# Context projection in two row halves of TensorE, with a key pipeline two steps shorter

## What was changed

The 192 channels are contracted as three pieces of 64 rows. The lower 64 rows of TensorE hold the key projection and the upper 64 rows the value projection, each with its own copy of the context and its own PSUM bank, and their matmuls alternate. The copies are loaded by two DMAs a step, and the layer norm's columns by eight small DMAs. The projection of the latents stays as it was, but with keys and values in turn. Sums of squares, norms and key scaling now stand in the same step as the raw keys, so that keys are turned two steps after their projection and scored four steps after it (three and six before). At the end the loop's drain is reordered, and 26 idle matmuls are put into it.

```diff
+CK = 64
+NCK = DC // CK
...
-LATE = 4
+LATE = 3
...
-        ctxt = v(take(2 * 2 * PAIR, parts=CT), "p (s k n) -> p s k n", s=2, k=2)
-        wc = two(take(2 * 512, parts=CT))
+        ctxt = v(take(2 * NCK * PAIR), "p (s k n) -> p s k n", s=2, k=NCK)
+        wc = v(take(NCK * C), "p (k n) -> p k n", k=NCK)
...
+        lane = (slice(0, CK), slice(CK, P))
...
-                sp.dma_start(ctxt[:, s], cT[bass.ds(g, 1)].rearrange("g p k n -> p (g k) n")
-                             ).then_inc(sem(f"ctx_in{s}"), 16)
+                for half in lane:
+                    sp.dma_start(ctxt[half, s], cT[bass.ds(g, 1)].rearrange("g p k n -> p (g k) n")
+                                 ).then_inc(sem(f"ctx_in{s}"), 16)
...
-            sp.dma_start(wc_raw, v(wkvT, "(k p) n -> p k n", k=2)).then_inc(sem("wc_in"), 16)
-            sp.dma_start(colc, cols_ctx).then_inc(sem("wc_in"), 16)
+            for l, half in enumerate(lane):
+                sp.dma_start(wc_raw[half], v(wkvT, "(k p) n -> p k n", k=NCK)[:, :, l * C:(l + 1) * C]
+                             ).then_inc(sem("wc_in"), 16)
+            for half in lane:
+                at = half.start
+                sp.dma_start(colc[half, 0], cols_ctx[0:CK, 0:3]).then_inc(sem("wc_in"), 16)
+                sp.dma_start(colc[at:at + 32, 1], cols_ctx[CK:, 0:3]).then_inc(sem("wc_in"), 16)
+                sp.dma_start(colc[at + 32:at + CK, 1], cols_ctx[0:32, 1:4]).then_inc(sem("wc_in"), 16)
+                sp.dma_start(colc[half, 2], cols_ctx[32:, 1:4]).then_inc(sem("wc_in"), 16)
...
                 reload(g, g % 2)
+                if g >= 2:
+                    copy_high(g - 2)
             with sp.Fori(2, NCP // 2 - 1) as it:
                 for s in range(2):
                     reload(2 * it + s, s)
-                    copy_high(2 * it + s - 4)
-            for g in range(NCP - 6, NPAIR - LATE):
+                    copy_high(2 * it + s - 2)
+            for g in range(NCP - 4, NPAIR - LATE):
...
             def pool_step(g, s):
                 if not isinstance(g, int) or 1 <= g < NPAIR + 1:
                     value_low(g - 1, 1 - s)
-                if not isinstance(g, int) or 2 <= g < NPAIR + 2:
-                    low(g - 2, s)
-                if not isinstance(g, int) or 1 <= g < NPAIR + 1:
-                    scale_keys(g - 1, 1 - s)
+                    low(g - 1, 1 - s)
+                scale_keys(g, s)
...
-            low(last - 2, 0)
-            scale_keys(last - 1, 1)
+            low(last - 1, 1)
             value_low(last - 1, 1)
...
                     values(g, s)
-                if has(g - 2, NPAIR):
-                    high(g - 2, s)
+                    square(g, s)
+                if has(g - 1, NPAIR):
+                    high(g - 1, 1 - s)
                 if has(g, NPAIR):
-                    square(g, s)
+                    value_high(g, s)
                 if has(g + 1, NCP):
                     deviation(g + 1, 1 - s)
-                if has(g - 1, NPAIR):
-                    key_norm(g - 1, 1 - s)
-                if has(g - 4, NPAIR):
-                    store_keys(g - 4, s)
-                if has(g, NPAIR):
-                    value_high(g, s)
+                key_norm(g, s)
+                if has(g - 2, NPAIR):
+                    store_keys(g - 2, s)
...
+            link(dve.memset(cmean, 0.0))
+            for half in lane:
+                ins = dve.memset(cmean[half, half], 1.0 / DC)
+            link(ins)
             dve.wait_ge(sem("pool_consts"), 1)
-            dve.wait_ge(sem("wc_in"), 32)
-            for k in range(2):
-                ins = dve.tensor_scalar(wc[:, k], wc_raw[:, k], colc[:, k:k + 1], None, ALU.mult)
+            dve.wait_ge(sem("wc_in"), 160)
+            for k in range(NCK):
+                ins = dve.tensor_scalar(wc[:, k], wc_raw[:, k], colc[:, k, 0:1], None, ALU.mult)
...
+            link(dve.tensor_tensor(wc, wc, bank[7][:, 0:C].unsqueeze(1).to_broadcast([P, NCK, C]), ALU.subtract),
+                 "wprep_done")
...
-                dve.tensor_scalar(krm, ksd[:, s], RMS_EPS / RANGE, None, ALU.max).then_inc(sem("krm_done"), 1)
+                dve.tensor_reduce(krm, ksd[:, s], AX.X, ALU.max).then_inc(sem("krm_done"), 1)
...
-                if has(g - 1, NPAIR):
-                    sum_squares(g - 1, 1 - s)
+                sum_squares(g, s)
                 if has(g + 1, NCP):
                     ctx_aggr(g + 1, 1 - s)
-                if has(g - 1, NPAIR):
-                    key_scale(g - 1, 1 - s)
+                if has(g - 4, NPAIR):
+                    group_max(g - 4, g - 4, 6, s)
                 if has(g + 1, NCP):
                     ctx_rstd(g + 1, 1 - s)
-                if has(g - 6, NPAIR):
-                    group_max(g - 6, g - 6, 6, s)
+                key_scale(g, s)
...
-            sum_squares(last - 1, 1)
             latent_keys(last, 0)
-            key_scale(last - 1, 1)
-            first_max(last - 6)
             sum_squares(last, 0)
+            first_max(last - 4)
             key_scale(last, 0)
             last_scaled(last, 0)
+            late_copy(last - 2)
+            first_max(last - 3)
+            last_low(last, 0)
+            late_copy(last - 1)
+            first_max(last - 2)
             latent_values(last, 0)
-            first_max(last - 5)
-            late_copy(last - 3)
-            last_low(last, 0)
-            late_copy(last - 2)
-            first_max(last - 4)
-            late_copy(last - 1)
-            first_max(last - 3)
-            first_max(last - 2)
...
+            def in_lanes(dst, stationary, moving):
+
+                for k in range(NCK):
+                    for l, half in enumerate(lane):
+                        ins = pe.matmul(dst[l], stationary[half, k], moving[half, k], start=k == 0, stop=k == NCK - 1)
+                return ins
...
             def keys_values(g, s):
-                if isinstance(g, int) and g == NPAIR - 1:
-                    pe.wait_ge(sem("latent_weights_in"), 32)
-                    src, w = lnT, wl
-                else:
-                    pe.wait_ge(sem(f"ctx_in{s}"), 16 * (g - s) + 32)
-                    src, w = ctxt[:, s], wc
                 if not (isinstance(g, int) and g < 2):
                     pe.wait_ge(sem("kraw"), g - 1)
                     pe.wait_ge(sem("v_done"), g - 1)
+                pe.wait_ge(sem(f"ctx_in{s}"), 24 * (g - s) + 48)
                 for t in range(2):
-                    mine = [src[:, k, t * P:(t + 1) * P] for k in range(2)]
-                    product(bank[s][:, t * C:(t + 1) * C], mine, [w[:, k, 0:C] for k in range(2)])
-                    ins = product(bank[2 + s][:, t * C:(t + 1) * C], mine, [w[:, k, C:2 * C] for k in range(2)])
+                    ins = in_lanes((bank[s][:, t * C:(t + 1) * C], bank[2 + s][:, t * C:(t + 1) * C]),
+                                   ctxt[:, s, :, t * P:(t + 1) * P], wc)
                 ins.then_inc(sem("kv_mm"), 1)
+
+            def latent_keys_values(g, s):
+
+                pe.wait_ge(sem("kraw"), g - 1)
+                pe.wait_ge(sem("v_done"), g - 1)
+                pe.wait_ge(sem("latent_weights_in"), 32)
+                for l in range(2):
+                    for t in range(2):
+                        ins = product(bank[2 * l + s][:, t * C:(t + 1) * C],
+                                      [lnT[:, k, t * P:(t + 1) * P] for k in range(2)],
+                                      [wl[:, k, l * C:(l + 1) * C] for k in range(2)])
+                    ins.then_inc(sem("kv_mm"), 1)
...
-                if has(g - 3, NPAIR):
-                    turn_keys(g - 3, 1 - s)
-                if has(g - 6, NPAIR):
-                    first_scores(g - 6, s)
+                if has(g - 2, NPAIR):
+                    turn_keys(g - 2, s)
+                if has(g - 4, NPAIR):
+                    first_scores(g - 4, s)
...
             pe_step(NCP - 1, 1)
             last = NPAIR - 1
-            keys_values(last, 0)
-            for g in range(last - 3, last + 1):
-                turn_keys(g, g % 2)
-                first_scores(g - 3, (g - 3) % 2)
-            for g in range(last - 2, last + 1):
-                first_scores(g, g % 2)
+            latent_keys_values(last, 0)
+            turn_keys(last - 2, 0)
+            first_scores(last - 4, 0)
+            keep_clock(16, bank[1])
+            turn_keys(last - 1, 1)
+            first_scores(last - 3, 1)
+            keep_clock(4, bank[1])
+            first_scores(last - 2, 0)
+            turn_keys(last, 0)
+            first_scores(last - 1, 1)
+            keep_clock(6, bank[1])
+            first_scores(last, 0)
```

More of the change, by code:

```diff
@@ L131, in perceiver_layer @@
         lrw_sb = sb("lrw_sb", [P, 2])
-        small = sb("small", [P, 140])
+        small = sb("small", [P, 184])
         rt = sb("rt", [P, 232])
@@ L163, in wi_of @@
             return wi_res[:, e] if e < NRES else wi_late[:, e - NRES]
-        S = sb("S", [P, 13184])
```

(101 more changed lines are left out.)

## The computation

```python
xn = layernorm(x, ln_x_g, ln_x_b)            # context: 4096 x 192
ln = layernorm(latents, ln_l_g, ln_l_b)      # latents: 256 x 256
q = ln @ Wq.T
kv = jnp.concatenate([xn @ Wkv.T, ln @ Wlkv.T], axis=1)
k, v = (kv[..., :INNER], kv[..., INNER:])    # 256 channels each, 4 heads of 64
...
qn = rmsnorm(q, qn_g) * SCALE
kn = rmsnorm(k, kn_g)
attn = jnp.einsum('bhid,bhjd->bhij', qn, kn)
```

## Where the time went without the edit

| what | value |
|---|---|
| median of three timed runs | 305.89 us |
| the profiled execution: its own time, its span | 303.21 us, 301.4 us |
| mean granted TensorE clock | 0.972 of full speed |
| TensorE matmul busy | 259.0 us (86%) |
| VectorE (DVE) busy | 193.2 us (64%) |
| ScalarE (ACT) busy | 161.1 us (53%) |
| GpSimd (POOL) busy | 138.7 us (46%) |
| DMA | 37.70 MB, mean 125 GB/s |

### One profiled run, no edit

One profiled execution on the slowest core, in us unless ns is written; L12 is line 12 of the kernel. 1 busy time (PEld: TensorE's weight loads), 2 busy tenths in 40 slices (PEclk: granted clock), 3 DMA queues, 4 the chain that ended last, 5 costly groups with the idle time before them and its releaser, 6 DMA issues.

```text
span 301.4 us, 6406 instructions
## 1 busy us (share of the span) xinstructions
PE 259.0 (86%) x2093; PEld 194.6 (65%) x2093; DVE 193.2 (64%) x528; ACT 161.1 (53%) x345; POOL 138.7 (46%) x172
## 2 busy tenths in 40 slices
PE   1999799999993699889888896899786799999985
PEld 0578687877882389678787674678664554555652
DVE  2638676777779889999998653666544746522102
ACT  1153777888887689789787992121001314332311
POOL 2856677787788367566655782352011500000000
PEclk9999799999999789999999998899999979999999
DMA  7934224434514940180450804991000001366611
GB/s 202 337 99 111 58 68 124 138 93 119 139 36 123 393 183 3 23 275 3 135 163 2 276 22 129 381 411 77 0 0 2 0 0 12 130 198 227 233 42 35
DMA packets 30368, 37.70 MB, mean 125 GB/s; under 512 B 2244, under 2 KB 26436, under 8 KB 30212
## 3 DMA queue, kind: packets, MB, share of 16 engines
q1 hardware_dynamic: 28736, 34.87, 35.7%
q10 hardware_dynamic: 1608, 2.51, 2.7%
HBM read 35.38 MB, written 0.26 MB: 118 GB/s over the span
## 4 chain that ended last, share of the span: by engine, by line
PE 38%; DVE 26%; issue 7%; POOL 7%; ACT 5%; DVEq 1%; POOLq 0%; ACTq 0%
PE bank L1257 8%; PE bank L1634 6%; PE bank L1595 5%; DVE S L876 4%; PE bank L1392 3%; PE bank L1404 3%; DVE S L981 3%; PE bank L1393 3%; PE bank L1341 3%; POOL S L443 2%; POOL S L438 2%; PE bank L1406 2%; POOL R L449 1%; DVE small L865 1%; ACT S L650 1%
## 5 line engine op out<-in xcount | busy, mean ns | idle before, releaser
L1257 PE MATMUL bank<-S 96*128 96x256 f32 (+4 forms) x368 | 86.3, 388 | 5.0 <-DVE S L1030 1.8
L1257 PEld LDWEIGHTS bank<-S 96*128 96x128 f32 (+2 forms) x368 | 67.7, 190 | 18.7 <-ACT S L533 4.4
L650 ACT ACTIVATE S<-bank 128x512 f16<-128x512 f32 (+1 forms) x136 | 68.5, 621 | 10.7 <-PE bank L1393 10.5
L481 POOL TENSOR_TENSOR S<-S 128x256 f16<-128x256 f32 x68 | 51.8, 763 | 29.2 <-ACT S L650 18.3
L876 DVE TENSOR_REDUCE S<-bank 128x2 f32<-128x512 f32 (+1 forms) x68 | 46.2, 683 | 1.6 <-PE bank L1341 0.9
L981 DVE TENSOR_TENSOR S<-S 128x256 f16<-128x256 f32 x68 | 32.1, 475 | 8.4 <-PE bank L1406 4.4
L1392 PE MATMUL bank<-S,R 128*128 128x256 f16 x136 | 34.3, 279 | 1.6 <-ACT S L650 1.1
L1393 PE MATMUL bank<-S,R 128*128 128x256 f16 x136 | 34.1, 277 | 0.0
L1404 PE MATMUL bank<-R,S 128*128 128x129 f16 x272 | 32.5, 220 | 1.2 <-POOL S L481 0.9
L1406 PE MATMUL bank<-R,S 128*128 128x65 f16 x272 | 30.7, 192 | 0.0
L1341 PE MATMUL bank<-R,S 128*128 128x256 f16 (+1 forms) x136 | 27.3, 285 | 2.9 <-DVE S L876 2.5
(11 more groups left out here) (209 smaller groups left out, 412.2 us busy)
## 6 DMA issues: line engine op xcount, KB each, us to landing
R<-in_wo_dram SPq DMA_DIRECT2D x11, 1024.0 KB, 5.8
R<-in_wi_dram SPq DMA_DIRECT2D x6, 1024.0 KB, 12.6
wi_res<-in_wi_dram SPq DMA_DIRECT2D x5, 1024.0 KB, 7.5
S<-in_ctx_dram SPq DMA_DIRECT2D x16, 192.0 KB, 2.7
S<-in_ctxT_dram SPq DMA_DIRECT2D x16, 192.0 KB, 2.7
R<-R SPq DMA_DIRECT2D x13, 128.0 KB
rowv<-in_rows_dram ACTq DMA_DIRECT2D x1, 1280.5 KB, 9.8
S<-in_gates_dram SPq DMA_DIRECT2D x1, 768.0 KB, 4.6
```

The lines of the kernel that those rows point to most:

```text
L481: pool.tensor_tensor(p_lo[:, s, 0:T], prob[:, s, 0:T], p_hi[:, s, 0:T], ALU.subtract).then_inc(sem("plo0_done"), 1)
L650: ins = act.activation(dst[:, s], bank[s % 2], ACT.Exp, scale=1.0 / (RANGE * RANGE))
L1257: ins = pe.matmul(dst, lhsT[k], rhs[k], start=k == 0, stop=k == n - 1)
```

## Timing with the edit

Run time went up by 3.0%.

The changed kernel took 313.38 us (median of 4 runs, 311.51 to 315.45) against 305.86 us before. The ratio is 1.030, 95% interval 1.025 to 1.035: slower by 3%, on the other side of the forecast.

A forecast was written before the change was run, and what follows sets the result against it. The prediction took TensorE as the fullest engine of the projection loop, with ScalarE next. Step -8.5, drain -3, clock -1 and start +1.5 sum to -11, so 305.9 becomes 295 us, range 288 to 304.

The forecast's parts named there:

- the row halves overlap: In the projection on TensorE, paired 64-row instructions run side by side at 0.115 us each: 24 take 2.8 us, not 3.64.
- strongest way to the other side: In the projection, row halves don't overlap: 5.5 us replace 3.64, adding 28 us, some 334 us; chance of slower overall 0.12.
- ScalarE binds next: In the projection loop, once TensorE's step falls to about 3.6 us, ScalarE's 3.6 us of work a step sets the limit.
- a new step of 3.85 us: Projection loop: a step falls from 4.43 to 3.85 us, in-order waits included; 0.58 x 15 saves about 8.5 us.
- the start, put at 1.5 us: At the kernel's start, eight more weight and column loads cost about 3.4 us of issue, of which 1.5 us reach the end.
- the drain, 3 us and 1 for the clock: Before the attention, the shorter pipeline saves 3 us of drain, and idle matmuls win back 1 us of lost clock.

## Looking back

### Why the prediction was wrong

The main cause of the 7.5 us is that every load that feeds the projection was doubled or split, and that these loads stood on the path that sets the time. With all of them single again (the same bytes of context and weights in SBUF, the small column load issued first, nothing of the computation changed) the kernel took 301.87 us instead of 313.38; the kernel before took 304.92 beside it. In the traces the attention then started 9.1 us sooner. The row halves themselves cost nothing that could be measured, and they shortened the projection; how much of that reaches the end is open. With full rows in the same short pipeline the kernel took 305.16 us, but its attention started only 0.4 us later than with row halves and single loads.

**Right: the row halves overlap.** The prediction took 0.115 us for an instruction from pairs in column halves. Measured were 24 instructions in 2.86 us, 0.119 each; the projection fell from 3.64 to 2.86 us. The Trainium skill, "TensorE: Matmul & The Clock Gate", Part 3 (Packing small matmuls), says that matmuls in different row groups run at the same time. This trace agrees: 0.119 us each, against 0.23 for full ones in turn. The strongest way to the other side that the prediction named, halves that don't overlap at 334 us, is not what happened.

**Wrong: "ScalarE binds next", a new step of 3.85 us, worth 8.5 us.** This is the step that failed most. It compared the engines' busy time and left out the queue of loads. There are two context buffers, so the load for the next step but one can start only when a projection has freed its buffer. In the changed kernel a projection ended at 56.55 + 2.86 = 59.41; SyncE issued a copy of keys at 59.97, the context at 60.90, the two transposed halves from 61.48 to 62.78, each landing about 3.5 us after the start of its issue, and the projection that used them began at 65.47. So two steps take 2.86 + 6.06 = 8.92 us, 4.46 each, and a faster projection shortens only the 2.86. In the kernel before, the same trip had time to spare. A projection ended at 61.52 + 3.64 = 65.16 us, and the load that it made room for was issued at 67.16:

```profile
67.16 0.34 SPq L332 DMA_DIRECT2D S<-in_ctxT_dram  x1
...
70.43 3.69 PE L1257 MATMUL bank<-S 96*128 96x256 f32 x16
```

It landed about 2.7 us later, near 69.9, some 0.6 us ahead of the projection that used it. The change took this away: the second load starts about 0.7 us behind the first, and each lands after 3.5 us and not 2.7. The measured steps were 4.66 us against 4.44, so 11 steps cost 2.4 us where the prediction's 0.58 a step would have brought 6.4. (The prediction counted 15 steps, 8.5 us; four of them lie in the fill.) Of the 2.4 us, 1.7 are one projection at 4.55 us, in a stretch with a mean granted clock of 0.86, so partly at the lower of the two levels (1.2 and 2.4 GHz), behind a wait of 1.56 us; the kernel before had one such projection in its 11 steps too, 4.48 us where the others took 3.6 to 3.7. Whether the waits pulled the clock down wasn't tried. With the two context loads of a step made one, the step was 4.24 us and the kernel took 306.97 us. It still stayed above 3.85, since the copy, the load and its landing remained: TensorE still waited for the context ahead of six projections.

The size of the next limit was short as well. The prediction took ScalarE's work from one window of 12 us as 3.6 us a step. Over ten whole steps it is 37.06 us before, 3.7 a step, and 38.45 us with all loads single, 3.85 a step. So a step of 3.85 us would have left ScalarE no idle time at all. With all loads single the step was 4.18 us, ScalarE was busy for 92% of it, and TensorE, with the 3.6 us of work that was predicted, for 86%.

**Wrong: the start, put at 1.5 us.** VectorE had to wait for ten loads until 12.96 us instead of two until 5.84, and the first projection began 5.6 us later. The prediction counted eight issues (3.4 us) and then let less than half of it reach the end, with no row to support this: the first projection needs what VectorE makes from these columns. The issues took 4.5 us, the second weight load put them 1.0 us later, and the last column load landed some 6.7 us after its issue where the one load of the kernel before took 4.5. One column load instead of eight gave 309.44 us, with the first projection at 16.27 us; with the column load issued first and one weight load as well, it began at 14.00 us.

**Left out: the turning of the queries.** It had moved from step 3 to step 2, in a line that the diff above passes over. There the split queries weren't ready, and TensorE stood still for 3.0 us ahead of the turning, with the next projection behind it. The prediction didn't look at the order of one-time work in the first steps. Put back to step 3, on top of single loads, it brought 301.87 down to 299.25 us.

**Right: the drain, 3 us and 1 for the clock.** From the last context projection to the attention it took 18.2 us where it had taken 21.7, so 3.5 us came back, near the 4 forecast. The granted clock over this stretch was 1.00, and 0.91 before. How the 3.5 us divide between the shorter pipeline and the idle matmuls wasn't tried. So the total was right, and its two parts stay unproven. The shorter pipeline with the old projection took 305.16 us, no change: it gained 2.7 us in the drain and 1.9 in the loop, and lost 3.6 between the first projection and step 4, where the queries' wait of 3.0 us stands.

Predicted were -8.5, -3, -1 and +1.5. Measured up to the attention were +2.4 (loop), -3.5 (drain) and +8.3 (start and first steps). A further 1.0 us lies behind the attention's start, where no line was changed; that stretch was 195.8 to 199.9 us long in the eight kernels, and its cause is open. Open too is how much of a step the copy's place ahead of the load costs: with the copy a step later the kernel took 311.15 us, not clear of 313.38, but TensorE then waited 8.0 us for the copy.

### What to carry to other kernels

When the fullest engine of a double-buffered loop is made faster, work out the round trip of a buffer before naming the next limit: time of use, what stands ahead in the issuing queue, the issues, the landing. Take each engine's work over whole steps, not from one window. If an operand must lie in two partition halves, have it laid out in memory so that one load fills both. Small loads that the first computation needs are issued ahead of bulk loads, and one-time work in a pipeline's fill has to be placed anew when the pipeline is shortened.

### What the hardware showed that was not expected

A column load of 4.5 KB landed 7.5 us after its issue when it stood third, behind two weight loads of 192 KB, and in 1.8 us when it was issued first; in the kernel before, 1.5 KB behind one weight load of 384 KB took 4.5 us. It isn't free: the weight load behind it landed in 6.2 us, where it took 4.5 when it was first. The first projection still began sooner. The DMA view of the kernel with all loads single (size, us from issue to landing):

```profile
small<-in_cols_ctx_dram SPq DMA_DIRECT2D x1, 4.5 KB, 1.8
```

The transposed context over 96 partitions landed in 2.7 us (192 KB), over 64 partitions in 3.5 (two loads of 192 KB each), and over all 128 in 3.4 (384 KB). The Trainium skill, "SBUF — State Buffer", "Can I just issue two DMAs to hit both halves?", answers no: such loads serialize, and one transfer over all partitions is the way. The trace agrees in direction: the second of two loads landed some 4.2 us after the first was issued (0.7 + 3.5), one load of the same bytes in 3.4, and with one load the kernel took 6.4 us less.
